# A graph kernel's bucket sums: a six-deep ring of loads, parts added by TensorE, folds by VectorE

### What is the reference?

```python
idx_i, idx_j = (pairlist[0], pairlist[1])
x_ij = h[idx_j] * Wij
agg = jax.ops.segment_sum(x_ij, idx_i, num_segments=n_atoms)
out = ssp(agg @ w_o1 + b_o1) @ w_o2 + b_o2
```

### What does the change do?

The bucket loads alone stay in SyncE's queue, in a ring of six buffers of 15 times 128 rows; the last bucket gets a buffer of its own. ScalarE's queue carries the stores and the loads of the parts, behind the reload of x that it already had. ScalarE's copy and GpSimd's fold are gone: TensorE adds the two parts into the first 64 columns in PSUM with two f32 products by the identity, and VectorE sums the three column blocks from PSUM in one reduction. VectorE makes the one-hots two buckets ahead of its reductions.

```diff
+RING = 6
...
-def thirds(eng, body):
+def sixths(eng, body, ahead=0):
+
+    with eng.Fori(0, (NBK - ahead) // RING) as i:
+        for t in range(RING):
+            body(RING * i + t, t, i)
+    for b in range((NBK - ahead) // RING * RING, NBK):
+        body(b, b % RING, b // RING)
...
 # SyncE
-            def turn(b, t, i):
-                if not isinstance(b, int):
-                    sp.wait_ge(bucket_summed, b + 4)
-                    sp.sem_inc(window_turn, 1)
-                    load_bucket(b + 3, t)
-                store_agg(b, t)
-                if not isinstance(b, int):
-                    load_parts(b + 3, t)
...
+            for t in range(RING):
+                load_bucket(t, t)
+            with sp.Fori(0, (NBK - 1) // RING - 1) as i:
+                for t in range(RING):
+                    sp.wait_ge(bucket_summed, RING * i + t + 4)
                     sp.sem_inc(window_turn, 1)
+                    load_bucket(RING * i + t + RING, t)
+            sp.dma_start(last_bucket.rearrange("p r c -> p (r c)"),
+                         m.msg_tab[(NBK - 1) * BROWS:NBK * BROWS, :].rearrange("(p r) c -> p (r c)", p=P)).then_inc(last_in, 16)
+            for b in range((NBK - 1) // RING * RING, NBK - 1):
+                sp.wait_ge(bucket_summed, b - RING + 4)
+                load_bucket(b, b % RING)
+            sp.wait_ge(agg_done, NBK + 3)
...
 # TensorE
             def add_bucket(b, t, i):
+                last = isinstance(b, int) and b == NBK - 1
+                rows_here = last_bucket if last else bucket[t]
                 pe.wait_ge(nodes_hot, b + 4)
-                pe.wait_ge(sums_out, b + 1)
+                pe.wait_ge(agg_done, b + 1)
...
                 for r in range(n):
-                    mm = pe.matmul(ps_bucket[t], hots[:, :, r], bucket[t][:, r, 0:3 * F], start=(r == 0), stop=(r == n - 1))
+                    mm = pe.matmul(ps_bucket[t % 3], hots[:, :, r], rows_here[:, r, 0:3 * F], start=(r == 0),
+                                   stop=(last and r == n - 1), skip_group_check=True)
+                if not last:
+                    pe.wait_ge(parts_in[t % 3], 16 * (RING // 3 * i + t // 3) + 16)
+                    for k in range(2):
+                        mm = pe.matmul(ps_bucket[t % 3][:, 0:F], m.ident[:, :], before_rest[t % 3][:, F * k:F * k + F], start=False,
+                                       stop=(k == 1), skip_group_check=True)
                 mm.then_inc(bucket_summed, 1)
...
 # ScalarE, behind the reload of x
-            def copy_sums(b, t, i):
-                act.wait_ge(bucket_summed, b + 4)
-                act.wait_ge(agg_done, b + 1)
-                nc.scalar.copy(sums[t], ps_bucket[t]).then_inc(sums_out, 1)
-            thirds(act, copy_sums)
+            for s in range(2):
+                act.wait_ge(parts_out[s], 16 * (NBK - s))
+
+            def load_parts(b, t):
+                act.dma_start(before_rest[t], m.agg_parts[bass.ds(b * P, P), :]).then_inc(parts_in[t], 16)
+
+            def store_agg(b, t, i):
+                act.wait_ge(agg_done, b + 4)
+                act.sem_inc(window_turn, 1)
+                act.dma_start(m.agg_sum[bass.ds(b * P, P), :], agg[t % 3]).then_inc(agg_out[t % 3], 16)
+                if not isinstance(b, int) or b + 3 < NBK - 1:
+                    load_parts(b + 3, t % 3)
+            for t in range(3):
+                load_parts(t, t)
+            sixths(act, store_agg, 4)
...
 # VectorE
+            def add_parts(b, t, i):
+                dve.wait_ge(bucket_summed, b + 4)
+                dve.wait_ge(agg_out[t % 3], 16 * (RING // 3 * i + t // 3) + 16)
+                nc.vector.tensor_reduce(agg[t % 3], ps_bucket[t % 3].rearrange("p (n f) -> p f n", n=3), AX.X,
+                                        ALU.add).then_inc(agg_done, 1)
+
+            def bucket_turn(b, t, i):
+                if not isinstance(b, int) or b + 2 < NBK:
+                    hot_nodes(b + 2, (t + 2) % RING, i + (t + 2) // RING)
+                add_parts(b, t, i)
...
 # GpSimd
-                nc.gpsimd.tensor_tensor(small[t], sums[t][:, F:2 * F], sums[t][:, 2 * F:3 * F], ALU.add).then_inc(halves, 1)
...
-                    nc.gpsimd.tensor_tensor(first_parts[t], before_rest[t][:, 0:F], before_rest[t][:, F:2 * F], ALU.add).then_inc(parts_added, 1)
...
-                    nc.gpsimd.tensor_tensor(small[t], small[t], first_parts[t], ALU.add).then_inc(parts_added, 1)
...
-                nc.gpsimd.tensor_tensor(agg[t], sums[t][:, 0:F], small[t], ALU.add).then_inc(agg_done, 1)
```

More of the change, by code:

```diff
@@ L884, in filter_stages @@
     node_early = m.xs_wide[:, 3554:3554 + P * BT // 2].bitcast(BF16).rearrange("p (n r) -> p n r", r=BT)
-    bucket = [m.arena[:, BT * MROW // 2 * t:BT * MROW // 2 * (t + 1)].bitcast(BF16).rearrange("p (r c) -> p r c", c=MROW)
-              for t in range(3)]
+    bucket = [m.arena[:, REST * MROW // 2 * t:REST * MROW // 2 * (t + 1)].bitcast(BF16).rearrange("p (r c) -> p r c", c=MROW)
+              for t in range(RING)]
+    last_at = RING * REST * MROW // 2
+    last_bucket = m.arena[:, last_at:last_at + BT * MROW // 2].bitcast(BF16).rearrange("p (r c) -> p r c", c=MROW)
     node_hot = [v.bitcast(BF16) for v in slots(0, P * BT // 2, 3)]
@@ L889, in filter_stages @@
     low_bits = [v.bitcast(BF16) for v in slots(9216, BT // 2, 3)]
-    sums = slots(9280, 3 * F, 3)
-    small = slots(9856, F, 3)
     agg = slots(10048, F, 3)
     before_rest = slots(10240, 2 * F, 3)
-    first_parts = slots(10624, F, 3)
     e_attr, e_weight = attr, weight
@@ L965, in filter_stages @@
         deg_final, tables_put, srcT_done = sem("deg_final"), sem("tables_put"), sem("srcT_done")
-        bucket_in = [sem(f"bucket_loaded{t}") for t in range(3)]
+        bucket_in = [sem(f"bucket_loaded{t}") for t in range(RING)]
+        last_in = sem("last_bucket_loaded")
         parts_in, parts_out = [sem(f"parts_loaded{t}") for t in range(3)], [sem("parts_stored0"), sem("parts_stored1")]
@@ L971, in filter_stages @@
             sem("segment_lows"), sem("segment_hots"), sem("segment_summed"), sem("segment_halves"), sem("segment_folded"))
-        x_back, parts_added = sem("x_loaded_again"), sem("parts_added")
+        x_back = sem("x_loaded_again")
         agg_out = [sem(f"agg_stored{t}") for t in range(3)]
-        low_put, nodes_hot, bucket_summed, sums_out, halves, agg_done = (
-            sem("low_bits"), sem("node_hots"), sem("bucket_summed"), sem("sums_copied"), sem("agg_halves"), sem("agg_done"))
+        low_put, nodes_hot, bucket_summed, halves, agg_done = (
+            sem("low_bits"), sem("node_hots"), sem("bucket_summed"), sem("agg_halves"), sem("agg_done"))
         tabs_in, added_up, agg_put = sem("tables_in"), sem("tables_summed"), sem("agg_put")
@@ L1077, in sync_windows @@
             sp.wait_ge(scattered[1], 128 * (G // 2) + 16 * PUT)
-            for s in range(2):
-                sp.wait_ge(parts_out[s], 16 * (NBK - s))
             def load_bucket(b, t):
[L1083 to L1087, removed]
-                             m.msg_tab[bass.ds(b * BROWS + REST_AT, REST * P), :].rearrange("(p r) c -> p (r c)", p=P)).then_inc(bucket_in[t], 16)
@@ L1090, in load_parts @@
[L1090 to L1094, removed]
-                sp.sem_inc(window_turn, 1)
-                sp.dma_start(m.agg_sum[bass.ds(b * P, P), :], agg[t]).then_inc(agg_out[t], 16)
-            def turn(b, t, i):
-                if not isinstance(b, int):
-                    sp.wait_ge(bucket_summed, b + 4)
-                    sp.sem_inc(window_turn, 1)
-                    load_bucket(b + 3, t)
-                store_agg(b, t)
-                if not isinstance(b, int):
-                    load_parts(b + 3, t)
@@ L1107, in sync_windows @@
[L1107 to L1119, removed]
@@ L1120, in sync_windows @@
-            for t in range(3):
-                sp.wait_ge(agg_out[t], 16 * ((NBK + 2 - t) // 3) + 16)
+                sp.dma_start(bucket[t].rearrange("p r c -> p (r c)"),
+                             m.msg_tab[bass.ds(b * BROWS + REST_AT, REST * P), :].rearrange("(p r) c -> p (r c)", p=P)).then_inc(bucket_in[t], 16)
+            for t in range(RING):
[3 more added lines that the diff above has]
+                    sp.wait_ge(bucket_summed, RING * i + t + 4)
+                    sp.sem_inc(window_turn, 1)
+                    load_bucket(RING * i + t + RING, t)
@@ L1268, in add_bucket @@
             def add_bucket(b, t, i):
+                last = isinstance(b, int) and b == NBK - 1
+                rows_here = last_bucket if last else bucket[t]
                 pe.wait_ge(nodes_hot, b + 4)
-                pe.wait_ge(sums_out, b + 1)
+                pe.wait_ge(agg_done, b + 1)
                 n = bucket_rows(b)
-                hots = node_hot[t][:, 0:P * n].rearrange("p (n r) -> p n r", r=n)
+                hots = node_hot[t % 3][:, 0:P * n].rearrange("p (n r) -> p n r", r=n)
                 for r in range(n):
```

(42 more changed lines are left out.)

### Where does the old version spend its time?

The page is one execution under the profiler, slowest core; times in us unless marked ns, Lnnn a source line. Parts: engine busy times, 40 slices in busy tenths (PEclk is TensorE's granted clock), DMA queues, the critical chain, the costliest instruction groups (busy, mean ns, idle before and its releaser), DMA issues. The chain is left out here.

```text
span 7200.9 us, 155445 instructions
## 1 busy us (share of the span) xinstructions
PE 5812.0 (81%) x42118; PEld 4172.9 (58%) x42118; DVE 5347.3 (74%) x14364; ACT 3576.2 (50%) x5684; POOL 5041.9 (70%) x5314
## 2 busy tenths in 40 slices
PE   7777878777787777777777775666899999999996
PEld 6555555555555555555555554555566666666664
DVE  7677777777777888888888884445777777777776
ACT  2555555555555555555555552026344444444444
POOL 4577777777777777777777775534777777777775
PEclk6666666666666888887778776667999999999997
DMA  4222222212122444443333334754422222222224
GB/s 129 80 84 88 85 87 74 58 56 58 56 58 82 120 119 120 120 119 102 98 98 97 97 97 135 248 160 131 115 75 73 74 74 74 75 74 74 74 74 134
DMA packets 511529, 692.23 MB, mean 96 GB/s; under 512 B 257049, under 2 KB 367834, under 8 KB 509788
## 3 DMA queue, kind: packets, MB, share of 16 engines
q1 hardware_dynamic: 321088, 360.45, 17.7%
q0 software_dynamic: 176768, 311.96, 14.7%
q10 hardware_dynamic: 13448, 17.67, 0.9%
HBM read 447.72 MB, written 241.85 MB: 96 GB/s over the span
## 5 line engine op out<-in xcount | busy, mean ns | idle before, releaser
L1703 POOL DMA_INDIRECT msg_tab<-big x3224 | 3163.4, 981 | 1064.4 <-issue 1014.6
L2248 POOL DMA_INDIRECT big<-y_parts,big x1520 | 1497.2, 985 | 571.6 <-issue 483.8
L2331 ACT CAST big<-ps 128x980 bf16<-128x980 f32 x852 | 830.7, 975 | 1164.5 <-PE ps L2277 1164.5
L2384 DVE TENSOR_SCALAR big<-big,dstF 128x441 bf16<-128x441 f16 (+1 forms) x3408 | 1045.8, 339 | 334.8 <-PE ps L2277 331.9
L2290 PE MATMUL ps<-big 128*128 128x384 bf16 x6958 | 1267.1, 325 | 0.0
L1392 ACT CAST big<-ps 128x512 bf16<-128x512 f32 x403 | 236.0, 586 | 1534.7 <-DMA msg_tab<-big 1529.2
L2290 PEld LDWEIGHTS ps<-big 128*128 128x128 bf16 x6958 | 614.5, 97 | 367.9 <-issue 0.3
L1187 PE MATMUL ps<-big 2*128 2x512 bf16 x806 | 332.9, 504 | 555.6 <-ACT big L1376 555.6
L1195 PE MATMUL ps<-big 128*128 128x128 f32 x3224 | 707.4, 390 | 9.0 <-ACT big L1387 4.4
L1195 PEld LDWEIGHTS ps<-big 128*128 128x128 f32 x3224 | 640.6, 295 | 17.2 <-ACT big L1387 17.0
L1500 DVE TENSOR_REDUCE big<-big 128x8 f32<-128x784 f32 x403 | 629.5, 1562 | 0.0
(11 more groups left out here) (293 smaller groups left out, 11019.0 us busy)
## 6 DMA issues: line engine op xcount, KB each, us to landing
arena<-msg_tab SPq DMA_DIRECT2D x97, 727.5 KB, 4.7
big<-msg_tab SPq DMA_DIRECT2D x97, 630.5 KB
big<-in_edge_attr SPq DMA_DIRECT2D x403, 128.0 KB
msg_tab<-big POOLq DMA_INDIRECT x3224
big<-msg_tab SPq DMA_DIRECT2D x97, 388.0 KB
msg_tab<-big SPq DMA_DIRECT2D x97, 291.0 KB
big<-y_parts,big POOLq DMA_INDIRECT x1520
big<-h_parts SPq DMA_DIRECT2D x403, 48.0 KB
```

What stands on the lines that cost most here:

```text
L1703: nc.gpsimd.indirect_dma_start(out=m.msg_tab[:, :], out_offset=bass.IndirectOffsetOnAxis(ap=sidx[s][:, j:j + 1], axis=0), in_=row[s][:, j, ...
L2248: nc.gpsimd.indirect_dma_start(out=m.grow[s][:, 3 * D * j:3 * D * j + 3 * D], out_offset=None, in_=m.y_parts[:, :], in_offset=bass.Indirec ...
L2331: nc.scalar.copy(m.cnt[h][:, :, SLOTS * i:SLOTS * i + SLOTS].rearrange("p h (a w) -> p h a w", a=2), ps_cnt[i % 2][:, :, 0:SIDE * HALF].re ...
L2384: last = nc.vector.tensor_scalar(hot_cols(i, t), m.iota_half[:, 0:width_m[t]], 512.0 * h, m.dstF[:, bass.ds(at, 1)], ALU.add, ALU.is_equal)
```

### What were the times without the change?

| what | before |
|---|---|
| median of three runs | 7202.44 us |
| profiled execution: its time, its span | 7202.74 us, 7200.9 us |
| busy share of the span: TensorE, VectorE, ScalarE, GpSimd | 81%, 74%, 50%, 70% |
| bucket stage, first to last copy from PSUM (98 of them) | 4430.9 to 4777.3 us |
| f32 128x128 products of the edge loop, mean of one | 390 ns |

### What happened to the run time?

Faster: a run takes 0.9% less time than it did.

| | before | after |
|---|---|---|
| median of four runs | 7201.1 us (7197.4 to 7202.9) | 7138.0 us (7129.3 to 7148.0) |
| ratio | | 0.991, 95% interval 0.9894 to 0.9925 |
| profiled execution: time, span | 7202.7, 7200.9 us | 7129.3, 7127.4 us |
| last scatter of the edge loop starts | 4418.2 us | 4416.0 us |
| first and last copy (after: reduction) from PSUM start | 4430.9, 4777.3 us | 4449.2, 4699.9 us |

The profiled execution is one of the faster ones, so its 73.5 us are split here, not the 63 of the medians. By the table: from the last scatter to the last copy or reduction 359.1 us became 283.9 (-75.2); from there to the first gather 252.0 became 243.3 (-8.7); the second layer's gathers, which the change doesn't touch, took 2074.6 us instead of 2061.9 (+12.7); the edge loop -2.2; the rest -0.1.

The account below looks back on a forecast made before the run. The prediction took the latency of a ring of three to bound the bucket stage: 3.54 to 2.85 us for 98 buckets saves 68 us, some 15 are given back, net about 52, so 7,150 us, range 7,115 to 7,188.

Parts of the forecast that it names:

- A ring of three bound the stage by its latency: Bucket stage: latency of three loads in flight, not a full engine, sets 3.54 us a bucket; VectorE idles 200 us.
- From 3.54 to 2.85 us a bucket: Bucket stage: with six loads in flight the fuller of DMA and TensorE decides; 98 buckets save 68 us.
- full DMA engines at 2.7: Bucket stage: about 843 KB a bucket at 320 GB/s when full takes 2.7 us.
- TensorE at 2.0 to 3.3: Bucket stage: 15 products plus two f32 products take 3.3 us a bucket at the low clock, 2.0 at the high.
- a milder way to slower: Bucket stage: a parts load lands late behind six large transfers; no size given.
- The 0.4 us for the reduction: VectorE in the bucket stage: estimated reduction from PSUM, besides 0.20 + 1.26 us, keeping VectorE below the average bucket time.
- 15 us given back at the start: Stage start: first parts queue behind the x reload, and TensorE can't finish bucket 0 without them; some 15 us lost.
- Net 52 us: Whole kernel: 68 us less in the bucket stage, some 15 us given back at its start; about 52 us net.
- The strongest way to slower: Bucket stage: clock stays low, f32 products cost over 1.1 us, TensorE needs 3.75 us a bucket; about 7,235 us.

### Why was the prediction right, and where its terms were off?

Forecast were 7,150 us in 7,115 to 7,188; measured 7138.0 us. "Stage" is the time from the last scatter of the edge loop to the last copy or reduction, a "result" one such copy or reduction. The main cause of the gain is the depth of the ring of bucket loads: put into the kernel before alone, six buffers instead of three brought 7136.7 us, as much as the whole change. It isn't the only way to part of that gain: with the ring back at three in the changed kernel, the rest of the change alone took 7163.9 us, still 37 less than before. On top of the depth the rest of the change cancels itself: the f32 products for the parts with the fold by VectorE took 30.5 us more off the stage, the second queue put 18.2 us back on, and the longer VectorE program cost 12.7 us in another layer.

- **A ring of three bound the stage by its latency.** Right. VectorE waited 199.7 us for bucket loads before and none after, and depth alone gave 65 us. Part of that latency came from what stood between two loads: with the shorter chain and the loads alone in their queue, a ring of three took 2.97 us a bucket (sixth to 96th result) instead of 3.45.
- **From 3.54 to 2.85 us a bucket, between full DMA engines at 2.7 and TensorE at 2.0 to 3.3.** The mechanism was right in that the wait for loads went and the clock rose; which of the two engines would decide, it had wrong, and the size was too cautious. Between the sixth and the 96th result a bucket took 3.45 us before and 2.61 after. (3.54 is the time of first to last copy shared by 98; there are 97 steps in it, 3.57 each, with a standstill of 15 us behind the reload of x.) The clock went from 0.57 to 0.70 granted to 0.93 to 0.99, so TensorE stayed near 1.42 + 0.66 = 2.1 us. The sum of DMA rested on 320 GB/s at a full share; 336 were moved at 97.6%, and other kernels of the same stage moved over 400. A share near 100% was no ceiling. What held the 2.6 us was the ring of three of the parts: reduction, store, load that lands 5.3 us after its issue, product. Named only as a milder way to slower, it was the next bound: six parts buffers took the kernel to 7120.6 us, six buffers for the sums as well to 7104.6. The 0.4 us for the reduction, given without a row, measured 0.36.
- **15 us given back at the start, the first parts behind the reload of x.** Right in kind, too large. The first result did come 18.3 us later, but the kernel before stood still behind the same reload too, after its third bucket; by the sixth result the changed kernel was 7.5 us behind. One queue instead of two won 18.2 us of stage, but only 3.5 of them at the start. That this number is close to the forecast 15 is luck.
- **Net 52 us.** 73.5 in the profiled execution, 63 in the medians. The stage won 75.2, not 52: 75.6 by the pace of 90 buckets, 7.1 at its last two results, less 7.5 at the start. Two terms were missing. The tail behind the last result was 8.7 us shorter; 5.3 of it lie between the last read of PSUM and the next layer's first instruction (4.9 us instead of 10.1), about 1 of them GpSimd's last additions; the rest stays open. And the second layer lost 12.7 us, since its loop on VectorE lies at another place in a program that is 69 instructions longer; 69 idle instructions alone cost the kernel before 12 us (ratio 1.0017, 1.0008 to 1.0027), and 64 more in changed kernels took the loss away. So the closeness of 7,150 to 7138.0 owes something to luck: the stage's gain was 23 us larger than forecast, and a loss that it hadn't foreseen took 12.7 of that back.
- **The strongest way to slower, a clock that stays low with 3.75 us on TensorE,** didn't occur: the clock was at the high level for nearly all of the stage behind the standstill, and the f32 pair took 0.66 us. Its price at the low clock was right: 1.01 to 1.12 us in the lines that show it.

The pauses fit what the Trainium skill states in "Advanced Engine Details and Errata", section ISA Cache: instructions are cached in two lines of 256. This loop has over 600 instructions on VectorE as compiled, so it would have to fetch on every turn, and where it begins would decide how many lines it touches; that is my reading of the page, not its words. The trace agrees in that one more transfer comes with each turn and each pause, but its transfers are of about 8 KB (0.77 MB in 94), not of a line's 16 KB. That the fetch is what VectorE waits for is inferred; shown is that the place alone makes both appear. The 6 to 8 us that the 64 extra instructions cost between the stage and the gathers (251.6 against 243.4 us) are another matter: they were put behind VectorE's last reduction, on the path, and 5.4 us of the cost lie right there.

### What carries over to other kernels?

If an engine waits for a load at 77% busy DMA engines, deepen the ring first: that alone gave 65 us here, before any work was moved between engines. Then deepen every small ring on the same chain, and don't trust a DMA share near 100% as a sign that the bytes are the limit: 336 GB/s stood at 97.6% and 407 at 105%; taking bytes away told it. A second queue is no gain in itself: here it cost 18 us, some 4 at the start, where the first small load stood behind 2.9 MB of x, and some 15 by a slower pace whose cause is open. When a stage begins with a standstill that moves from one step to another, compare the kernels behind it and not from the first result. And an idle instruction is free only off the path: 64 of them behind the last reduction cost 5.4 us.

### What did the runs show of the hardware?

- The DMA engines moved 336, 345 and 368 GB/s at shares of 0.976, 0.97 and 1.01 as the rings were deepened, and 405 to 407 GB/s at 1.04 to 1.05 (4480 to 4630 us) with everything in one queue. With two queues and smaller bucket loads (12 rows of 15) it was 400 at 1.06. The Trainium skill's "DMA: Bandwidth & Descriptors", sections Specifications and "Measured", gives about 358 GB/s as the limit of HBM for each of two cores that share it and says that its higher figures are of a core alone; with one core at work the 407 GB/s agree.
- With the same depth of six in all rings, one queue instead of two took the pace from 2.31 to 2.14 us a bucket, and the parts landed 6.1 us after their issue instead of 8.4.
- A load of 64 KB issued right behind 2.9 MB in the same queue landed after 22.6 us; elsewhere in the stage it took 5.3.
- A VectorE program of 3,786 or 3,788 instructions had a pause of about 3.6 us (up to 3.8) in each turn of a later layer's loop, which took 12 to 15 us longer. Programs of 3,719, 3,731, 3,749, 3,756, 3,850 and 3,852 instructions had none.
- Semaphore increments on VectorE took 0.08 us each: 64 of them 5.4 us.
- TensorE's granted clock in 50 us rose from 0.57 to 0.70 to 0.93 to 0.99 (levels of 1.2 and 2.4 GHz). Before, TensorE stood still 0.3 to 1.6 us ahead of most buckets and some 2.7 ahead of others; after, from nothing to 1.9 us, and the group behind the break of 1.81 us ran at the low clock.
